# A vision tower on one core: the router's logit product four probability steps sooner, narrower and fewer idle products, two low parts on GpSimd

## The chip, the cores and the metric

The kernel runs on one core of a Trainium2 chip, in one launch. The metric is the device time in microseconds (us), median of several executions. The engines are TensorE (PE; its weight loads are listed apart as PEld), VectorE (DVE), ScalarE (ACT), GpSimd (POOL) and SyncE (SP, which here only issues transfers). PE's clock has two levels, 1.2 and 2.4 GHz; the profile lists the granted clock as a share of the higher.

## The reference

The input is 4 batch items of 64 channels, 128 times, 64 variables. Three stages follow, each added to a running token tensor of 4 x 1024 tokens x 64 channels:

```python
h = tok(x, W)                              # patches, FFT and projection as one product
h = h + ssm(layernorm(h))                  # conv, cumprod/cumsum scan, then a norm over ALL tokens (batch norm)
z = layernorm(h)
q, k = rope(rmsnorm(z) @ wq.T), rope(rmsnorm(z) @ wk.T)
y = softmax(causal(q @ k.T / sqrt(16))) @ v        # 4 heads, 2 key heads, 1024 tokens
z1 = z + y @ wo.T
flat = rmsnorm(z1)
probs = softmax(flat @ router_w.T)                 # 8 experts, the two best kept, renormalised
out = z1 + sum_e weights[e] * ((silu(flat @ w1[e].T) * (flat @ w3[e].T)) @ w2[e].T)
return h + out
```

## The kernel before, in words

Tokens stand along the free axis, channels along partitions, two batch items stacked (a *pair*; there are 2). Halves of 512 tokens are the unit of most elementwise work; `UNITS` is 4. Every engine's program is written out by hand and waits on semaphores.

**Batch product and norms.** After the state-space part, PE multiplies the sums over all tokens by a mean matrix (L1368, "the batch product"); it waits for two reductions on DVE (`tot_ready` at L1014, `vtot_ready` at L1016). Ahead of it stand four products of the two norm banks (L1340) and `HOLD_FOR[4]` idle products on zeros (L1235, 128 columns each), which compute nothing. From its result DVE and ACT derive a scale and a shift, PE centers all tokens (L1375), and the two norms, the query and key products and the rotations follow one from another.

**Rotations.** Six items: query pair 0 in two halves, key in two halves, query pair 1 in two halves. For each, DVE makes two products (L1055, L1056), POOL adds them (L541), ACT rounds the sum to the short float format (L748, `rot_high`), and DVE subtracts to get the low part (L1062, `rot_split`). SP stacks high and low parts into the operands of the attention for one batch item after another. POOL then blanks a tile (L578), adds the mixer's output to the token tensor in four halves (L582), and goes on to its work in the attention.

**Scores and probabilities.** A list of *slots* shares three PSUM banks (`slot % 3`). Most slots are *units*: score products of a block of 128 queries against up to 512 keys (L1476 adds the mask, L1482 multiplies), of which DVE takes the maximum (L1093). Other slots carry one step of the chain behind the attention: `turn` transposes the maxima of a half (L1457), `wo` and `var` make the output product and the variance of pair 0, `route` makes the router's logits of pair 0 (L1534, 8 products of 16 columns), `back` transposes the routing weights (L1539). A slot may start only when what stood three slots before it in the same bank has been read by DVE or ACT (`free_slot`). Slots are woven by the string `ORDER` with 96 *probability steps* (`p`; L1502, then ACT's exponential L850) and 48 *value groups* (`v`; L1518). `CHAIN_AT` says before which probability step each chain slot stands. Within `ORDER` the slots follow the steps, so naming another step moves the chain slot past units, steps and value groups, and moves by as much the work of ACT and DVE that is hung on that step: ACT's exponential of the logits (L796) stands two steps behind, DVE's choice of the two best (L1153 to L1175, 21 small instructions) four steps behind. After slots 10 to 22 (`HOLD_SLOTS`) PE makes one product of the identity with itself into bank 4 that nobody reads (L1396).

**Experts.** Once the list is through, PE makes the hidden products of batch item 0, expert pair 0, and so on: three products a term (L1558), silu on ACT (L884), a product on DVE (L1218), then the product back to 64 channels (L1633 to L1637), which DVE multiplies with the routing weights of each token (L1207). These are written to memory by SP after `back`, and read back broadcast (L446, L460). The first three hidden products stand ahead of the last words of `ORDER` (`EARLY_UPS`).

Of the kernel before, what the change touches and what calls it, by code (L numbers as in the profile page):

```python
# [19 lines left out]
ALU = mybir.AluOpType  # L20
ACT = mybir.ActivationFunctionType
AX = mybir.AxisListType
F32 = mybir.dt.float32
# [3 lines left out]
P = 128  # L27
# [19 lines left out]
TURNS = DUOS * DTURNS  # L47
LATE_MOVES = (1,)
HOLD = 8
HOLD_FOR = (3, 6, 8, 12, 4, 6)  # L50
VALUES_AT, HOLD_SCORES = 2, 24
HOLD_SLOTS = range(10, 23)
WARM = 12
# [41 lines left out]
TURN_LAG = 2  # L95
SPLIT_AT = 52
DEN_LAG = 9
CHAIN_AT = {('wo', 0, 0): 56, ('wo', 0, 1): 67, ('var', 0, 0): 68, ('var', 0, 1): 69, ('route', 0, 0): 81, ('back', 0, 0): 92}
ORDER = ("23s p 3s p s p 3s p 2s p 2s p s p 2s v 2s v s p 2s p 5s p s p 2s p s v 3s v s v 3s p 2s 2p 3s v p 3s p s p s "
# [6 lines left out]
def ring_plan(units, groups):  # L106
# [17 lines left out]
    for k in range(len(HALVES) - 1):  # L124
        dens.setdefault(last[k] + DEN_LAG - 1, []).append(k)
    for name, n in CHAIN_AT.items():
        side.setdefault(n, []).append(name)
# [27 lines left out]
def vit_tower(nc, x, tok_W, params_d, dft_d, rope_d, masks_d, w1_d, w3_d, w2_d, out):  # L155
# [12 lines left out]
    with ExitStack() as ctx:  # L168
# [3 lines left out]
        def sem(name):  # L172
            return ctx.enter_context(nc.semaphore(name))

        ps = ctx.enter_context(nc.psum_tensor("ps", [P, 8, HALF], F32))
# [11 lines left out]
        high = sb("high", [P, PAIRS, TOK], F32R)  # L187
        low = sb("low", [P, PAIRS, TOK], F32R)
# [11 lines left out]
        def par(name, rows=slice(0, P)):  # L200
            a, w = cols[name]
            return params[rows, a:a + w]
# [4 lines left out]
        def cut(t, c):  # L207

            return t[:, HALF * c:HALF * (c + 1)]
# [23 lines left out]
        prod_cos, prod_sin = tile(8), tile(9)  # L233
# [27 lines left out]
        shift, dist, var = small[:, 13:14], small[:, 14:15], small[:, 15:16]  # L261
# [20 lines left out]
        centered2 = sem("centered2"); sq2_ready = sem("sq2_ready"); var2_ready = sem("var2_ready")  # L282
        s2_ready = sem("s2_ready"); logs_ready = sem("logs_ready"); normed_ready = sem("normed_ready"); r_ready = sem("r_ready"); hr_ready = sem("hr_ready")
        rot_ready = sem("rot_ready"); rot_taken = sem("rot_taken"); rot_sum = sem("rot_sum")
        rot_high = sem("rot_high"); rot_split = sem("rot_split")
        v_ready = sem("v_ready"); v_placed = sem("v_placed"); v_blank = sem("v_blank")
        pads_blank = sem("pads_blank")
        keys_in = [sem(f"keys_in{b}") for b in range(BATCH)]; queries_in = [sem(f"queries_in{b}") for b in range(BATCH)]; max_staged = sem("max_staged"); max_placed = [sem(f"max_placed{i}") for i in range(2)]
# [31 lines left out]
        rot_items = [("q", 0, 0), ("q", 0, 1), ("k", 0, 0), ("k", 0, 1), ("q", 1, 0), ("q", 1, 1)]  # L320
# [63 lines left out]
        def _(sp):  # L384
# [77 lines left out]
                                     ).then_inc(gates_in[b][e // 2], 16)  # L462

            def late_operands(b):
                sp.wait_ge(rot_split, len(rot_items))
                stack_queries(sp, b)
                stack_keys(b)

# [36 lines left out]
        def _(pool):  # L505
# [32 lines left out]
            for i in range(len(rot_items)):  # L538
                pool.wait_ge(rot_taken, 2 * i + 2)
                a, b = cut(prod_cos, i % 2), cut(prod_sin, i % 2)  # L540
                pool.tensor_tensor(a, a, b, ALU.add).then_inc(rot_sum, 1)  # L541

            def parts_and_base(p):

# [29 lines left out]
                pool.wait_ge(w_rounded, 1)  # L574
                pool.tensor_tensor(w_low, w_raw, w_high.bitcast(F32), ALU.subtract).then_inc(w_split, 1)

            pool.wait_ge(rot_split, len(rot_items))
            pool.memset(rden, 1.0).then_inc(den_blank, 1)  # L578
            for u in range(UNITS):
                h = cut(H[:, u // 2, :], u % 2)  # L580
# [325 lines left out]
        def _(dve):  # L906
# [158 lines left out]
            for i in range(len(rot_items) + 1):  # L1065
                if i == 4:
                    low_part(i - 1)
                if i < len(rot_items):
                    if i >= 2:
                        dve.wait_ge(rot_split, i - 1)  # L1070
                    rotate(i)
                if i and i != 4:
                    low_part(i - 1)
                if i == 0:
                    both_norms(3)
                if i < 2:
                    layer_norm(2 * i)
                    layer_norm(2 * i + 1)
# [105 lines left out]
            for n in range(NSTEP):  # L1184
                for at in range(slots_until[n - 1] if n else 0, slots_until[n]):
                    kind, a, c = slots[at]
# [41 lines left out]
        def _(pe):  # L1228
# [114 lines left out]
            mixer_center(1, 1)  # L1343
            idle_products(HOLD_FOR[0])
            mixer_var(1, 1)
            idle_products(HOLD_FOR[1])
            mixer_in(1, 1)
            mixer_y(1, 0)
            idle_products(HOLD_FOR[2])
            mixer_ssm(1, 1)  # L1350
# [4 lines left out]
            pe.wait_ge(shift_ready, 1)  # L1355
            idle_products(HOLD_FOR[3], 5)
            mixer_y(1, 1)
# [5 lines left out]
            plain_part(3)  # L1363
            idle_products(HOLD_FOR[4], 2)

            pe.wait_ge(tot_ready, 2)
            pe.wait_ge(vtot_ready, 1)
            pe.matmul(ps[:, 5, 0:2], par("bn_mean"), both, start=True, stop=True).then_inc(bnmean_ready, 1)  # L1368
            idle_products(HOLD_FOR[5], 2)

# [3 lines left out]
            for u in range(UNITS):  # L1374
                pe.matmul(ps[:, norm_banks[u], :], scaled_center, cut(mix[:, u // 2, :], u % 2),  # L1375
                          start=False, stop=True).then_inc(centered2, 1)
# [13 lines left out]
                        if (u, j) == (UNITS - 1, 3):  # L1390
                            mm.then_inc(v_ready, 1)

            def hold_clock(bank, count):

                for _ in range(count):
                    pe.matmul(ps[:, bank, 0:P], par("ident"), par("ident"), start=True, stop=True)  # L1396

            pe.wait_ge(weights_scaled, 1)

# [207 lines left out]
            for at, (kind, n) in enumerate(pe_work):  # L1607
                if len(pe_work) - at in EARLY_UPS:
                    begin(EARLY_UPS.index(len(pe_work) - at))
                if kind == "slot":  # L1610
                    max_slot(n)
                    if VALUES_AT <= n < VALUES_AT + 2 * UNITS:
                        values(*divmod(n - VALUES_AT, 2))
                    if n in HOLD_SLOTS:
                        hold_clock(4, 1)
                elif kind == "prob":
                    prob_unit(n)
                else:
                    pv_group(n)
# [41 lines left out]
            for side, turn in pieces:  # L1661
                for blk in range(4):
                    pe.matmul(ps[:, blk, 0:P], acc[b % 2][:, side, P * blk:P * (blk + 1)], turn,  # L1663
                              start=side == 0, stop=False)
# [127 lines left out]
```

## Time and profile before

| | us |
|---|---|
| runs | 416.25, 412.79, 415.44 (median 415.44) |
| profiled execution, its own time | 410.86 |
| span of its trace (first to last instruction) | 409.1 |
| mean granted PE clock | 0.978 |
| busy PE, DVE, ACT, POOL | 381.7, 268.1, 216.3, 128.4 |

The profiled execution lies 4.6 us under the median of the runs; 1.8 us of it lie outside the span. All durations come from that one execution. Times in the trace count from the span's start. The experts' stage begins at about 266 us.

### The profile page before, as it was taken

The page shows a single profiled execution, that of the slowest core. Times are in us where ns is not written, and L with a number is a line of the kernel's source. Part 1 is how long each engine was busy: PE and PEld are TensorE (multiplying, and loading weights), DVE is VectorE, ACT ScalarE, POOL GpSimd, SP SyncE. Part 2 cuts the span into 40 slices and gives each one's busy share as a digit, 9 for nine tenths or more (in the row PEclk, how much of TensorE's full clock was granted, in tenths as well). Part 3 has the DMA queues.
Part 4 walks back from the last instruction along what each step waited for, and adds up shares of the span by engine and source line. Part 5 has one row for each costly group of instructions (what it writes and reads, how often), then busy time and mean ns, then how long its engine had stood idle before and what let it go on. Part 6 is the DMA issues. An engine that isn't in the chain of part 4 may idle for free. (4 is left out here: it accounts for less than half of the span.)

```text
span 409.1 us, 7502 instructions
## 1 busy us (share of the span) xinstructions
PE 381.7 (93%) x2888; PEld 207.5 (51%) x2888; DVE 268.1 (66%) x466; ACT 216.3 (53%) x331; POOL 128.4 (31%) x109
## 2 busy tenths in 40 slices
PE   7989997988799899999999989899898999999996
PEld 7744344553297444535435424354464554664654
DVE  0025677662987879998798575267597775576571
ACT  1127423538441524966876878594756353454350
POOL 1009961000552102130433264311345162072070
PEclk9999999999999979999999989699999999999999
DMA  7980000200172490000000005446209115700101
GB/s 256 435 349 2 2 2 0 103 2 1 22 176 65 113 216 20 14 2 14 4 14 2 16 14 126 103 157 203 66 0 198 35 33 190 222 3 2 26 2 26
DMA packets 15518, 33.10 MB, mean 81 GB/s; under 512 B 7084, under 2 KB 7340, under 8 KB 14972
## 3 DMA queue, kind: packets, MB, share of 16 engines
q1 hardware_dynamic: 11592, 30.47, 24.8%
q10 hardware_dynamic: 3892, 2.17, 1.8%
q8 instruction: 23, 0.38, 0.4%
q14 instruction: 11, 0.09, 0.1%
HBM read 21.35 MB, written 1.18 MB: 55 GB/s over the span
## 5 line engine op out<-in xcount | busy, mean ns | idle before, releaser
L1093 DVE TENSOR_REDUCE small<-ps 128x1 f32<-128x512 f32 (+3 forms) x160 | 92.3, 630 | 18.5 <-PE ps L1482 17.5
L850 ACT ACTIVATE early<-ps 128x1024 f32<-128x1024 f32 (+3 forms) x96 | 74.2, 809 | 40.5 <-PE ps L1502 39.2
L884 ACT ACTIVATE early<-ps 128x512 f32<-128x512 f32 x96 | 56.5, 599 | 61.5 <-PE ps L1558 54.4
L1558 PE MATMUL ps<-QT,KT 64*128 64x512 f32 x384 | 70.4, 410 | 1.9 <-ACT early L884 1.8
L1482 PE MATMUL ps<-KT,QT 64*128 64x512 f32 (+3 forms) x192 | 59.0, 414 | 0.9 <-DVE small L1093 0.3
L1558 PEld LDWEIGHTS ps<-QT,KT 64*128 64x128 f32 x384 | 38.2, 185 | 26.9 <-issue 17.2
L566 POOL TENSOR_SCALAR_AFFINE_SELECT early<-early 128x512 f32<-128x512 f32 x32 | 20.5, 640 | 97.0 <-ACT early L850 97.0
L1271 PE MATMUL ps<-work,params 128*128 128x512 f32 (+2 forms) x104 | 43.7, 615 | 7.0 <-DVE work L931 2.3
L1502 PE MATMUL ps<-QT,KT 64*128 64x512 f32 (+3 forms) x192 | 47.6, 408 | 1.8 <-ACT early L850 1.6
L1518 PE MATMUL ps<-early 128*32 128x512 f32 (+3 forms) x384 | 44.4, 542 | 0.3 <-ACT work L821 0.3
L1218 DVE TENSOR_TENSOR work<-early,ps 128x512 f32<-128x512 f32 x48 | 31.4, 682 | 14.0 <-ACT early L884 11.2
L1558 PE MATMUL ps<-QT,kparts 64*128 64x512 f32 x192 | 39.1, 390 | 0.0
L1207 DVE TENSOR_TENSOR work<-ps,early 128x512 f32<-128x512 f32 x32 | 20.6, 685 | 25.9 <-PE ps L1637 25.8
L1482 PEld LDWEIGHTS ps<-KT,QT 64*128 64x128 f32 x192 | 29.1, 190 | 15.2 <-DVE small L1093 14.0
L1502 PEld LDWEIGHTS ps<-QT,KT 64*128 64x128 f32 x192 | 23.7, 195 | 24.3 <-ACT early L850 15.4
L1265 PE MATMUL ps<-early,spec 64*64 64x256 f32 x512 | 29.9, 380 | 0.0
L1271 PEld LDWEIGHTS ps<-work,params 128*128 128x128 f32 (+2 forms) x104 | 13.8, 172 | 28.3 <-issue 12.4
L611 POOL TENSOR_TENSOR work<-work 128x512 f32<-128x512 f32 x8 | 10.3, 1290 | 50.8 <-DVE work L1207 50.2
L1265 PEld LDWEIGHTS ps<-early,spec 64*64 64x64 f32 x512 | 18.6, 133 | 13.8 <-issue 6.9
L1476 PE MATMUL ps<-masks 64*128 64x128 bf16 (+2 forms) x192 | 23.7, 221 | 1.8 <-DVE small L1093 1.3
L614 POOL TENSOR_TENSOR work<-work 128x512 f32<-128x512 f32 x14 | 18.1, 1291 | 16.2 <-DVE work L1207 15.1
L541 POOL TENSOR_TENSOR work<-work 128x512 f32<-128x512 f32 x6 | 8.3, 1395 | 46.0 <-DVE work L1056 46.0
(190 smaller groups left out, 607.5 us busy)
## 6 DMA issues: line engine op xcount, KB each, us to landing
early<-routing_weights SPq DMA_DIRECT2D x64, 128.0 KB, 3.1
early<-in_x SPq DMA_DIRECT2D x2, 2304.0 KB, 17.0
early<-in_x SPq DMA_DIRECT2D x2, 2048.0 KB, 13.5
QT<-high SPq DMA_DIRECT2D x16, 128.0 KB, 2.6
QT<-high SPq DMA_DIRECT2D x8, 256.0 KB, 4.8
QT<-low SPq DMA_DIRECT2D x8, 256.0 KB, 5.2
KT<-kparts SPq DMA_DIRECT2D x12, 128.0 KB, 2.6
work<-in_rope SPq DMA_DIRECT2D x2, 512.0 KB, 4.2
```

The costliest lines, as they stand in the source:

```text
L850: act.activation(PT[:, G % 4, 2 * a:2 * a + 2, 0:w], ps[:, bank:bank + 2, 0:w], ACT.Exp, scale=float(HD) ** -0.5).then_inc(probs_ready, 1)
L884: act.activation(silu1[:, n % 4, :], ps[:, n % 3, :], ACT.Silu).then_inc(silu_ready, 1)
L1093: dve.tensor_reduce(dst, src, AX.X, ALU.max).then_inc(maxed, 1)
L1207: dve.tensor_tensor(gated_y[u % 2][:, side, :], ps[:, 6 + side, :], gates[:, b % 2, 2 * q + side, :], ALU.mult).then_inc(gy_ready, 1)
L1218: dve.tensor_tensor(hid[n % len(hid)], silu1[:, n % 4, :], ps[:, 3 + n % 3, :], ALU.mult).then_inc(hid_ready, 1)
L1265: mm = pe.matmul(ps[CHAN * q:CHAN * (q + 1), 2 * g + half, 0:256], spec[rows, r, :], moving, start=r == 0, stop=r == PATCH - 1)
L1271: return pe.matmul(ps[rows, bank, :], lhsT, rhs, start=True, stop=True)
L1476: pe.matmul(at[:, :, keys], ident_of[rows, part, :], mask_ts[rows, part, keys].rearrange("p (h s) -> p h s", h=1) .broadcast_to([CHAN, nh, ...
L1482: mm = pe.matmul(ps[:, bank, at:at + ns * P], QT[rows, b, h // 2, P * tb:P * (tb + 1)], KT[rows, b, P * s0:P * (s0 + ns)], start=not diag, ...
L1502: mm = pe.matmul(ps[:, bank + g, 0:t1 - t0], KT[rows_of(g), b, P * j:P * (j + 1)], QT[rows_of(g), b, a, t0:t1], start=True, stop=True)
L1518: mm = pe.matmul(ps[32 * h:32 * h + 32, 7, t0 - HALF * half:HALF], V[:, b, j, h % 2, :], PT[:, G % 4, h, 0:t1 - t0], start=(j == 0), stop= ...
L1558: return pe.matmul(ps[:, bank, :], w[rows, q, i, :], cut(t[b], c)[rows], start=term == 0, stop=term == 2)
```

## The change

Four edits, apart from each other:

1. `HOLD_FOR[4]` goes from 4 to 0: no idle products between the plain parts of the norms and the batch product.
2. The 13 products behind the slots 10 to 22 have 32 moving columns instead of 128; their weights stay 128 x 128.
3. `route` stands before probability step 77 instead of 81.
4. The low parts of rotations 4 and 5 (the query's pair 1) are made on POOL, behind its six additions and ahead of the blank tile, instead of on DVE. What waited for all six on one semaphore waits for these two on a new one.

```diff
-HOLD_FOR = (3, 6, 8, 12, 4, 6)
+HOLD_FOR = (3, 6, 8, 12, 0, 6)
...
-CHAIN_AT = {('wo', 0, 0): 56, ..., ('route', 0, 0): 81, ('back', 0, 0): 92}
+CHAIN_AT = {('wo', 0, 0): 56, ..., ('route', 0, 0): 77, ('back', 0, 0): 92}
...
             def late_operands(b):
-                sp.wait_ge(rot_split, len(rot_items))
+                sp.wait_ge(late_split, 2)
...
+            for i in (4, 5):
+                kind, p, c = rot_items[i]
+                pool.wait_ge(rot_high, i + 1)
+                pool.tensor_tensor(cut(low[:, p, :], c), cut(prod_cos, i % 2), cut(high[:, p, :], c).bitcast(F32),
+                                   ALU.subtract).then_inc(late_split, 1)
...
-            pool.wait_ge(rot_split, len(rot_items))
+            pool.wait_ge(late_split, 2)
             pool.memset(rden, 1.0).then_inc(den_blank, 1)
...
-                if i and i != 4:
+                if i in (1, 2, 3):
                     low_part(i - 1)
...
-            def hold_clock(bank, count):
+            def hold_clock(bank, count, width=P):
                 for _ in range(count):
-                    pe.matmul(ps[:, bank, 0:P], par("ident"), par("ident"), start=True, stop=True)
+                    pe.matmul(ps[:, bank, 0:width], par("ident"), par("ident")[:, 0:width], start=True, stop=True)
...
                     if n in HOLD_SLOTS:
-                        hold_clock(4, 1)
+                        hold_clock(4, 1, 32)
```

The third edit moves instructions. On PE, near the end of the score units (`ps<-params,work 128x16` is the router's product, `KT,QT` a score unit, `QT,KT` probability steps of two rows each, `early` a value group, `ident_r,negmax` the last `turn`), before:

```order
L1482 MATMUL ps<-KT,QT 128x512
L1502 MATMUL ps<-QT,KT 128x512 x4
L1476 MATMUL ps<-masks 128x128
L1476 MATMUL ps<-masks 128x64
L1482 MATMUL ps<-KT,QT 128x512
L1518 MATMUL ps<-early 32x512 x4
L1502 MATMUL ps<-QT,KT 128x512 x4
L1518 MATMUL ps<-early 32x512 x4
L1502 MATMUL ps<-QT,KT 128x512 x2
L1457 MATMUL ps<-ident_r,negmax 8x128 x4
L1534 MATMUL ps<-params,work 128x16 x8
L1502 MATMUL ps<-QT,KT 128x512 x2
```

The same place of the change:

```order
L1487 MATMUL ps<-KT,QT 128x512
L1507 MATMUL ps<-QT,KT 128x512 x2
L1539 MATMUL ps<-params,work 128x16 x8
L1507 MATMUL ps<-QT,KT 128x512 x2
L1481 MATMUL ps<-masks 128x128
L1481 MATMUL ps<-masks 128x64
L1487 MATMUL ps<-KT,QT 128x512
L1523 MATMUL ps<-early 32x512 x4
L1507 MATMUL ps<-QT,KT 128x512 x4
L1523 MATMUL ps<-early 32x512 x4
L1507 MATMUL ps<-QT,KT 128x512 x2
L1462 MATMUL ps<-ident_r,negmax 8x128 x4
```

The router's product has moved ahead of a probability step, the last score unit, two value groups and the last `turn`; it is slot 170 instead of 172, so it takes over the bank that the last score unit had.

On ACT, at the same place (`spec<-spec 128x128` is the exponential of the logits, `early<-ps` those of the probability steps, `work<-work` a logarithm and an inverse of denominators), before:

```order
L850 ACTIVATE early<-ps 128x1024 x4
L778 ACTIVATE work<-work 128x512
L850 ACTIVATE early<-ps 128x1024
L828 ACTIVATE placing<-ps 8x512
L782 ACTIVATE work<-work 128x512
L850 ACTIVATE early<-ps 128x1024
L850 ACTIVATE early<-ps 128x2x384 x2
L796 ACTIVATE spec<-spec 128x128
```

The same place of the change:

```order
L855 ACTIVATE early<-ps 128x1024 x4
L783 ACTIVATE work<-work 128x512
L801 ACTIVATE spec<-spec 128x128
L855 ACTIVATE early<-ps 128x1024
L833 ACTIVATE placing<-ps 8x512
L787 ACTIVATE work<-work 128x512
L855 ACTIVATE early<-ps 128x1024
L855 ACTIVATE early<-ps 128x2x384 x2
```

The exponential of the logits now stands directly behind the logarithm L783, four exponentials sooner. DVE's order does not change there: the router's reduction already stood behind the last score unit.

On POOL, behind the additions of the rotations, in the change:

```order
L541 TENSOR_TENSOR work<-work 128x512 x6
L545 TENSOR_TENSOR low<-work,high 128x512 x2
L583 MEMSET work 128x1024
L587 TENSOR_TENSOR H<-H,mix 128x512 x4
```

The row L545 is new here; DVE lost its last `low<-work,high 128x512 x2`.

## Rows read from the trace of the kernel before

**Rows 1.** The page: each engine's busy time, its share of the span, its instructions.

```profile
PE 381.7 (93%) x2888; PEld 207.5 (51%) x2888; DVE 268.1 (66%) x466; ACT 216.3 (53%) x331; POOL 128.4 (31%) x109
```

**Rows 2.** Busy time by stretch: from:to, length, busy by engine, granted clock, transfers.

```profile
101.10:107.90 6.80, 3.92 (x12) 1.16 (x12) 6.72 (x11) 4.42 (x9) 2.80 (x2) 1.00 0.00 0
124.80:135.70 10.90, 10.90 (x68) 7.51 (x67) 7.39 (x15) 1.60 (x5) 0.62 (x1) 1.00 0.33 81
...
142.00:148.80 6.80, 6.80 (x30) 2.48 (x29) 4.36 (x8) 0.98 (x2) 0.64 (x1) 0.50 0.86 205
...
237.60:241.00 3.40, 2.28 (x24) 1.12 (x26) 3.37 (x5) 3.25 (x5) 3.40 (x3) 0.99 0.10 39
241.00:244.40 3.40, 3.40 (x20) 0.70 (x12) 2.32 (x4) 1.15 (x2) 2.12 (x2) 0.50 0.01 2
...
254.70:258.10 3.40, 1.56 (x20) 0.51 (x20) 3.01 (x9) 2.60 (x4) 1.27 (x2) 0.99 1.02 234
258.10:264.90 6.80, 6.77 (x30) 2.81 (x32) 0.00 (x0) 3.15 (x8) 1.29 (x3) 0.50 0.34 75
```

**Rows 3.** Timeline of PE around `back`: start, duration, what, [idle before <- releaser].

```profile
250.89 1.06 PE L1518 MATMUL ps<-early 128*32 128x512 f32 x8
...
255.84 0.42 PE L1518 MATMUL ps<-early 128*32 128x128 f32 x8
258.13 0.45 PE L1539 MATMUL ps<-params,spec 128*128 128x128 f32 x1 [1.87 <-DVE spec L1175]
...
260.52 1.93 PE L1518 MATMUL ps<-early 128*32 128x512 f32 x8
```

**Rows 4.** Timelines of DVE and ACT, from the router's logits to the experts.

```profile
257.70 0.29 DVE L1175 TENSOR_TENSOR spec<-spec 128x128 f32<-128x128 f32 x1
...
245.08 0.63 ACT L778 ACTIVATE work<-work 128x512 f32<-128x512 f32 x1
...
250.35 0.30 ACT L796 ACTIVATE spec<-spec 128x128 f32<-128x128 f32 x1
...
266.11 1.58 ACT L884 ACTIVATE early<-ps 128x512 f32<-128x512 f32 x3
```

**Rows 5.** Timeline of PE where `route` leaves and arrives.

```profile
238.35 0.72 PE L1502 MATMUL ps<-QT,KT 64*128 64x512 f32 x3
240.19 0.26 PE L1476 MATMUL ps<-masks 64*128 64x128 bf16 x2 [1.12 <-DVE small L1093]
...
245.58 1.91 PE L1534 MATMUL ps<-params,work 128*128 128x16 f32 x16
247.41 0.68 PE L1502 MATMUL ps<-QT,KT 64*128 64x512 f32 x4
```

**Rows 6.** Timeline of PE: one idle product of the score slots and what follows.

```profile
124.82 0.49 PE L1396 MATMUL ps<-params 128*128 128x128 f32 x2
125.24 0.26 PE L1476 MATMUL ps<-masks 64*128 64x128 bf16 x2
```

**Rows 7.** Timeline of PE and DVE around the batch product.

```profile
88.30 1.05 PE L1235 MATMUL ps<-work 128*128 128x128 f32 x8
...
88.43 0.16 DVE L1016 TENSOR_REDUCE small<-small 128x1 f32<-128x3 f32 x1 [0.69 <-ACT work L719]
...
89.19 0.28 PE L1368 MATMUL ps<-small,params 128*128 128x2 f32 x2
```

**Rows 8.** Timelines of DVE and POOL at the first units, and a later `negmax`.

```profile
119.72 6.81 DVE L1093 TENSOR_REDUCE small<-ps 128x2 f32<-128x256 f32 x12 [0.22 <-PE ps L1482]
...
119.56 0.96 POOL L578 MEMSET work<- 128x1024 f32 x1 [1.45 <-DVE low L1062]
120.47 4.96 POOL L582 TENSOR_TENSOR H<-H,mix 128x512 f32<-128x512 f32 x4
...
126.56 0.18 DVE L1108 TENSOR_SCALAR negmax<-small 128x16 fp32r<-128x16 f32 x1
...
241.97 1.20 DVE L1108 TENSOR_SCALAR negmax<-small 128x16 fp32r<-128x16 f32 x1
```

More of the change, by code:

```diff
@@ L97 @@
 DEN_LAG = 9
-CHAIN_AT = {('wo', 0, 0): 56, ('wo', 0, 1): 67, ('var', 0, 0): 68, ('var', 0, 1): 69, ('route', 0, 0): 81, ('back', 0, 0): 92}
+CHAIN_AT = {('wo', 0, 0): 56, ('wo', 0, 1): 67, ('var', 0, 0): 68, ('var', 0, 1): 69, ('route', 0, 0): 77, ('back', 0, 0): 92}
 ORDER = ("23s p 3s p s p 3s p 2s p 2s p s p 2s v 2s v s p 2s p 5s p s p 2s p s v 3s v s v 3s p 2s 2p 3s v p 3s p s p s "
@@ L284, in vit_tower @@
         rot_ready = sem("rot_ready"); rot_taken = sem("rot_taken"); rot_sum = sem("rot_sum")
-        rot_high = sem("rot_high"); rot_split = sem("rot_split")
+        rot_high = sem("rot_high"); rot_split = sem("rot_split"); late_split = sem("late_split")
         v_ready = sem("v_ready"); v_placed = sem("v_placed"); v_blank = sem("v_blank")
```

## The prediction

> **What bounds the kernel now.** I read the page first. PE is busy for 93% of the span, the others for at most 66% [rows 1]. So every edit has to be read at PE: what PE does there, what it waits for, and at which clock it runs.
>
> Second, the table by stretches [rows 2]. Its column of the granted clock: 142.0 to 148.8, 241.0 to 244.4 and 258.1 to 264.9 us stand at 0.50, that is 1.2 GHz; all else at 2.4. Ahead of the last two PE was idle for a third and for more than half of the stretch (2.28 of 3.40 and 1.56 of 3.40 us busy). But 101.1 to 107.9 has PE busy for only 3.92 of 6.80 us and keeps the full clock, so idle time alone doesn't settle it.
>
> Third, the timelines at the places of the four edits. `back` on PE starts at 258.13 after 1.87 us in which PE waits for DVE's last routing instruction, which ends at 257.99 [rows 3, 4]. This is the longest wait of PE behind the scores, and the clock falls right as it ends. A value group of the same shape takes 1.93 us at half clock and 1.06 at full [rows 3], a ratio of 1.82.
>
> **Edit 1, batch product.** The idle products start at 88.30 and the batch product at 89.19, while the reduction it needs ended at 88.59 (88.43 + 0.16) [rows 7]. The products therefore cost the difference, less what a release takes. With 0.15 us for that, the batch product starts at about 88.75: -0.4 us. Everything behind it up to the first scores is one chain of results, so I count it in full. Bounds: 0 (the release takes as long) and -0.6 (release at once).
>
> **Edit 2, narrow products.** In the stretch 124.8 to 135.7 PE is busy for all of 10.90 us and DVE for 7.39 [rows 2]: PE sets the pace, and DVE waits for each unit. One idle product takes 0.42 us from its start to the next instruction's [rows 6]. It has 2 records. The nearest narrow product is the router's: 16 records of 16 columns on 128 x 128 weights in 1.83 us (245.58 to 247.41), 0.114 each [rows 5], so 0.23 for two. Bounds per product are 0 and 0.42 - 0.23 = 0.19; over 13 products, 0 and -2.5 us. The router's records run in a row of 16, while here each product stands alone between products of another kind, and its weights have to be loaded all the same; so I take half, 0.1 each: -1.3. Behind the last one PE again waits for DVE, and I let 0.3 be lost there: -1.0 us.
>
> **Edit 4, low parts.** DVE gives up two subtractions that end before its first maximum. That maximum starts at 119.72 and was released by PE, after 0.22 us of waiting [rows 8]; PE's score itself waits for none of DVE's low parts. The cover for DVE is thus PE, and nothing is gained: 0. POOL gets two instructions more, each like an addition of its four (4.96 us for four, 1.24 each [rows 8]): 2.5 us. Of these 2.5, 1.45 lie where POOL now waits for DVE's last low part before it blanks the tile [rows 8], so its additions end 1.05 later than at 125.43, near 126.5; the operands of batch items 2 and 3 and POOL's first masks are wanted only after 130. What is late next is small: DVE's `negmax` at 126.56 then runs close to POOL's last addition. The same instruction took 0.18 us there and 1.20 at 241.97, with POOL adding beside it [rows 8]. I take 0, since the `turn` that reads it comes on PE only 0.8 us later; the bound is +0.4.
> The Trainium skill, "SBUF — State Buffer", section "Who interferes with whom", says that DVE and GpSimd share a pair of ports under an exclusive lock, so that the second to start waits for the whole instruction of the first; by it this term would be +0.4 instead of 0. The row of 1.20 us agrees.
>
> **Edit 3, the router.** (a) Its new place. PE now waits 1.12 us before the last unit, till 240.19, for a bank that DVE has to read [rows 5]. In the change the router's product inherits this very bank, one probability step sooner (some 0.35 us of work). So PE waits there 1.4 to 1.5 us: +0.3. The 1.83 us of the product itself only change place. PE, now free for `back` at 256.26, is free at 256.6.
> (b) The routing choice. ACT takes the logits' exponential behind its logarithm, which ends now at 245.71; but that logarithm and the steps ahead of it come later by the router's 1.83 us on PE, by 0.3, and by about 0.9 because part of it falls into the stretch at half clock [rows 2]: 248.7. The exponential then ends at 249.0 instead of 250.65 [rows 4], 1.65 us sooner, and DVE's chain behind it ends at 256.3. `back` finds it done, by a margin of only 0.3. So `back` starts near 256.6 instead of 258.13: -1.5 us. Bounds: 0 (chain drawn out by POOL's work) and -1.9.
> (c) The clock behind it. If PE no longer stands still for 1.87 us I expect it to keep 2.4 GHz. The 6.77 us busy between 258.1 and 264.9 would then take 3.7, a gain of 3.1. Not all of it arrives. From `back` to ACT's first silu at 266.11 [rows 4] are 7.98 us. About 2.5 of them are ACT's own (a logarithm and an inverse, 0.63 each like L778, and a table load) and don't shrink; the other 5.5 go with PE and shrink to 3.0; and I leave 0.6 for the denominators' transfer, which no PE clock shortens. That makes 256.6 + 3.0 + 0.6 + 2.5 = 262.7, 3.4 us sooner, of which the clock gives 1.9. Bounds 0 and -3.1.
> The routing weights' way over memory starts 1.5 us sooner or more, while the first use moves by 3.4; it has more than that to spare.
>
> **Sum.** -0.4 - 1.0 + 0 - 1.5 - 1.9 = **-4.8 us**. Against the profiled execution's own 410.86 that is 406.1. The runs' median lies 4.6 us higher, and I apply the same difference to it: 415.44 - 4.8 = **410.6 us**. The experts' stage behind 266 us is PE's at full clock, and I expect it only to shift.
>
> **Rivals.**
> *A, the clock falls sooner among the units.* The narrow products leave PE with less work per slot; the stretch 142.0 to 148.8 shows that half clock begins where slots have no such product. One more stretch like 241.0 to 244.4 costs 3.4 - 3.4 / 1.82 = 1.5 us, two of them 3.0: 412.1 to 413.6. For it: nothing idles in 124.8 to 135.7 now, and the clock is full. Against: 101.1 to 107.9, with PE idle for 2.9 of 6.8 us at full clock [rows 2].
> *B, the stall stays or the clock falls anyway.* The margin in (b) is 0.3 us. If the choice is late by a microsecond, or if the waits around 240 and 253 are enough for the clock to fall, (c) is lost and some or all of (b): 412.5 to 414.0.
> *C, slower.* The narrow products lose the clock for the whole of the units' stretch. By the ratio, 10.9 us of PE's work cost 0.8 x 10.9 = 8.7 more at half clock, and the 6.3 us up to 142.0 at most another 5.0; the other gains stay. From 11.2 us of such work on, the loss of 9.0 outweighs the gain of 4.8 by over 1%: 419.3 to 424.3.
> The Trainium skill, "TensorE: Matmul & The Clock Gate", part "The HAM clock gate", says that the throttled clock is the default and that activity of the array releases it. By this rule the edits 1 and 2, which take away activity and nothing else, point to A and C. The three half-clock stretches agree with it, and 101.1 to 107.9 speaks against a strict reading; hence the chances below.
> *D, nothing.* The runs before differ by 0.8% among each other, and clock stretches that are not tied to these places could hide it all: 414 to 416.
>
> **Chances.** Forecast 58% (408.5 to 412.5), A 17%, B 12%, C 8%, D 5%. About 1% is what a measurement of this kernel can tell from no change; the limits are 411.3 and 419.6. Faster: 40 of the forecast's 58 (410.6 is near the limit), 4 of B, 2 of A: 0.46. Slower: C, and 2 for mishaps in A and D: 0.10. Same: the rest, 0.44. The range has to take in A and B above and, below, the whole of (c) and of edit 2 (-1.2 and -1.5 more): 406.5 to 415.0.
>
> **What would show it.** Right if `back` has no wait of over 0.4 us ahead of it and the stretch behind it is at 1.00; if the idle products of the slots are followed 0.3 to 0.35 us after their start; if the batch product stands about 0.45 us behind the plain parts; if DVE's first maximum is still released by PE. Wrong if the clock is at 0.50 anywhere between 120 and 140, if ACT or PE waits for DVE behind the new place of the router, or if ACT's first silu doesn't come sooner with `back`.

## The result and the profile after

The changed kernel takes **423.18 us** (median of four runs, 420.74 to 427.24), the kernel before 415.85 (median of four, 412.79 to 417.13): a ratio of 1.021 [1.014, 1.028]. Every ratio here and below uses only the executions within 1.5% of the fastest one of the same kernel, so it can differ from the quotient of the medians beside it. The time lies above the whole range that was predicted, and close to the upper end of rival C. Its profiled execution took 422.94 us, with a span of 421.2 and a mean granted clock of 0.947.

The page of the change, line of busy times and the granted clock in 40 slices of the span (10.5 us each):

```profile
PE 391.7 (93%) x2880; PEld 216.5 (51%) x2880; DVE 266.0 (63%) x464; ACT 216.2 (51%) x331; POOL 130.8 (31%) x111
...
PEclk9899999999995559999989988999999999999999
```

PE is busy 10.0 us longer than in [rows 1], with 8 fewer instructions; its share is the same 93%. The row `PEclk` says why: slices of 5 where the score units stand alone. The stretches, in the columns of [rows 2]:

```profile
101.10:107.90 6.80, 4.64 (x14) 1.42 (x14) 5.88 (x10) 5.84 (x11) 1.38 (x2) 1.00 0.00 0
124.00:127.00 3.00, 3.00 (x47) 2.61 (x45) 2.86 (x6) 1.01 (x4) 3.00 (x4) 1.00 0.40 93
127.00:157.70 30.70, 30.68 (x126) 18.90 (x125) 17.76 (x33) 6.82 (x11) 3.38 (x5) 0.50 0.39 96
246.40:249.90 3.50, 2.07 (x23) 1.19 (x21) 3.47 (x6) 2.60 (x4) 3.31 (x3) 0.99 0.13 42
249.90:256.70 6.80, 6.80 (x29) 3.77 (x28) 2.04 (x6) 1.21 (x2) 2.26 (x2) 0.50 0.00 1
256.70:269.10 12.40, 10.26 (x86) 3.51 (x85) 7.24 (x19) 11.15 (x18) 4.46 (x6) 1.00 0.47 100
269.10:276.00 6.90, 6.58 (x60) 2.82 (x56) 0.00 (x0) 3.52 (x8) 1.90 (x3) 1.00 0.70 154
```

Half clock lasts 30.7 us from 127.0, where it was 6.8 us from 142.0. PE was not idle in it (30.68 of 30.70). Around the router it lasts 6.8 us, where it was 3.4. Behind `back` it is gone (269.1 to 276.0 at 1.00), as forecast.

The table divides the difference of the two traces by milestones, in us of the span. The first score is PE's first product with the mask; `p0` and `p76` are probability steps; "first down" is the first product of 64 rows by which the experts go back to 64 channels (L1636 before; those of L1633 start 1.9 us earlier).

| | to first score | to p0 | to p76 | to `back` | to first down | to the end |
|---|---|---|---|---|---|---|
| before | 119.12 | 16.62 | 102.22 | 20.17 | 15.39 | 135.6 |
| change | 120.54 | 21.91 | 104.57 | 22.08 | 15.92 | 136.2 |
| difference | +1.4 | **+5.3** | +2.4 | **+1.9** | +0.5 | +0.6 |

The first column holds a stretch at half clock from 10.9 to 14.3, ahead of every edit, which the profiled execution of before doesn't have. Such stretches come in some executions of several of the kernels below, before's own runs in the experiments reach from 407.95 to 425.74 us, and so only the medians decide what an edit is worth: the two traces lie 12.1 us apart, the medians 7.3. The +2.4 holds the rest of the half clock, from `p0` at 142.5 to 157.7, and a stretch from 215.7 to 219.1; before had 142.0 to 148.8.

**Edits 1 and 4.** PE of the change at the batch product:

```profile
88.40 1.88 PE L1345 MATMUL ps<-H,params 128*128 128x512 f32 x4
90.54 0.35 PE L1373 MATMUL ps<-small,params 128*128 128x2 f32 x2 [0.27 <-DVE small L1021]
```

From the norm parts to the batch product it is 2.14 us, before 2.60: 0.46 sooner. DVE's first row of maxima is still released by PE, after a longer wait than the 0.22 of [rows 8], and its `negmax` runs undisturbed:

```profile
121.14 6.76 DVE L1098 TENSOR_REDUCE small<-ps 128x2 f32<-128x256 f32 x12 [2.99 <-PE ps L1487]
127.94 0.18 DVE L1113 TENSOR_SCALAR negmax<-small 128x16 fp32r<-128x16 f32 x1
```

**Edit 2.** PE among the units, at full clock, where the clock falls, and 8 us later (`params` 128x32 is the idle product):

```profile
126.24 0.41 PE L1401 MATMUL ps<-params 128*128 128x32 f32 x2
126.58 0.26 PE L1481 MATMUL ps<-masks 64*128 64x128 bf16 x2
...
127.11 0.63 PE L1401 MATMUL ps<-params 128*128 128x32 f32 x2
127.67 0.50 PE L1481 MATMUL ps<-masks 64*128 64x256 bf16 x2
...
135.83 0.67 PE L1487 MATMUL ps<-KT,QT 64*128 64x384 f32 x1
136.43 0.63 PE L1401 MATMUL ps<-params 128*128 128x32 f32 x2
...
137.74 0.63 PE L1401 MATMUL ps<-params 128*128 128x32 f32 x2
```

The first narrow product is followed 0.34 us after its start, where the wide one of [rows 6] took 0.42. From the second on it takes 0.56, and a unit of 384 columns with its product comes every 1.31 us (136.43 to 137.74). Before, the same units came every 0.86 us:

```profile
130.89 0.49 PE L1396 MATMUL ps<-params 128*128 128x128 f32 x2
...
131.75 0.49 PE L1396 MATMUL ps<-params 128*128 128x128 f32 x2
```

**Edit 3.** PE from the router to `back`:

```profile
247.43 0.39 PE L1507 MATMUL ps<-QT,KT 64*128 64x512 f32 x1
249.25 3.08 PE L1539 MATMUL ps<-params,work 128*128 128x16 f32 x16 [1.43 <-DVE small L1098]
252.26 0.79 PE L1507 MATMUL ps<-QT,KT 64*128 64x512 f32 x2
...
260.14 0.44 PE L1507 MATMUL ps<-QT,KT 64*128 64x384 f32 x2 [1.11 <-ACT early L855]
...
262.01 0.44 PE L1507 MATMUL ps<-QT,KT 64*128 64x384 f32 x2 [0.44 <-ACT early L855]
...
265.76 0.73 PE L1507 MATMUL ps<-QT,KT 64*128 64x512 f32 x4 [0.43 <-ACT early L855]
...
267.43 0.44 PE L1507 MATMUL ps<-QT,KT 64*128 64x384 f32 x2 [0.15 <-ACT early L855]
...
269.10 0.33 PE L1544 MATMUL ps<-params,spec 128*128 128x128 f32 x1
```

`back` has no wait ahead of it any more. But count the brackets: 1.43 + 1.11 + 0.44 + 0.43 + 0.15 = 3.56 us. Before, the same piece of the program had 1.12 at the last unit, 0.43 and 0.15 at probability steps, and 1.87 at `back`: 3.57 us. The stall was not removed, it stands at other places, and the part at the router now has 6.8 us at half clock behind it.

DVE's choice and ACT's way to the first silu:

```profile
266.77 0.29 DVE L1180 TENSOR_TENSOR spec<-spec 128x128 f32<-128x128 f32 x1
```

```profile
275.41 0.63 ACT L783 ACTIVATE work<-work 128x512 f32<-128x512 f32 x1 [2.54 <-DMA work<-work]
...
278.01 1.58 ACT L889 ACTIVATE early<-ps 128x512 f32<-128x512 f32 x3
```

The choice is done at 267.06, 2.0 us ahead of `back`, not 0.3. Counted from `p76` it is not early at all: 20.04 us, before 20.03. ACT's exponential of the logits ends 12.1 us behind `p76`, before 12.7, and DVE's choice behind it takes 7.9 us instead of 7.3. Yet the silu comes 8.91 us behind `back`, where it was 7.98: ACT now waits 2.54 us for the denominators' transfer. SyncE's queue shows what stands ahead of it:

```profile
262.15 0.53 SPq L440 DMA_DIRECT2D QT<-high  x1
...
269.20 1.20 SPq L441 DMA_DIRECT2D QT<-low  x1
270.51 1.70 SPq L433 DMA_DIRECT2D work<-work  x1
```

Eight transfers of tokens, 256 KB each, are issued directly ahead of the denominators' 128 KB, which take 4.9 us from issue to landing. Whether the tokens are the reason is tested by e4.

### The profile page after: what moved, and what is told of

Read it like the earlier page. It is cut to its first block and busy times, and to the rows that moved or that the text cites. A ratio compares the mean times of both kernels' runs of the same rounds, so it can differ in the third digit from the quotient of the medians.

```text
span 421.2 us, 7486 instructions
## 1 busy us (share of the span) xinstructions
PE 391.7 (93%) x2880; PEld 216.5 (51%) x2880; DVE 266.0 (63%) x464; ACT 216.2 (51%) x331; POOL 130.8 (31%) x111
## 5 line engine op out<-in xcount | busy, mean ns | idle before, releaser
L1487 PE MATMUL ps<-KT,QT 64*128 64x512 f32 (+3 forms) x192 | 64.4, 451 | 0.3
L1507 PE MATMUL ps<-QT,KT 64*128 64x512 f32 (+3 forms) x192 | 51.1, 425 | 3.4 <-ACT early L855 3.1
L1563 PEld LDWEIGHTS ps<-QT,KT 64*128 64x128 f32 x384 | 37.9, 184 | 29.8 <-issue 19.9
L1523 PE MATMUL ps<-early 128*32 128x512 f32 (+3 forms) x384 | 43.3, 531 | 0.3 <-ACT work L826 0.3
L1487 PEld LDWEIGHTS ps<-KT,QT 64*128 64x128 f32 x192 | 32.5, 211 | 15.2 <-DVE small L1098 13.5
L1507 PEld LDWEIGHTS ps<-QT,KT 64*128 64x128 f32 x192 | 25.2, 201 | 25.1 <-ACT early L855 17.7
L1481 PE MATMUL ps<-masks 64*128 64x128 bf16 (+2 forms) x192 | 25.2, 233 | 0.5 <-ACT work L792 0.2
```

Source lines behind the costliest of these rows:

```text
L1481: pe.matmul(at[:, :, keys], ident_of[rows, part, :], mask_ts[rows, part, keys].rearrange("p (h s) -> p h s", h=1) .broadcast_to([CHAN, nh, ...
L1487: mm = pe.matmul(ps[:, bank, at:at + ns * P], QT[rows, b, h // 2, P * tb:P * (tb + 1)], KT[rows, b, P * s0:P * (s0 + ns)], start=not diag, ...
L1507: mm = pe.matmul(ps[:, bank + g, 0:t1 - t0], KT[rows_of(g), b, P * j:P * (j + 1)], QT[rows_of(g), b, a, t0:t1], start=True, stop=True)
L1523: mm = pe.matmul(ps[32 * h:32 * h + 32, 7, t0 - HALF * half:HALF], V[:, b, j, h % 2, :], PT[:, G % 4, h, 0:t1 - t0], start=(j == 0), stop= ...
L1563: return pe.matmul(ps[:, bank, :], w[rows, q, i, :], cut(t[b], c)[rows], start=term == 0, stop=term == 2)
```

## Experiments

Theory 1: the narrow products alone cost the time, by the clock; edit 3 is about neutral, since its waits come back elsewhere; 1 and 4 are small gains. Theory 2: the clock stretch is a matter of the execution or of the other edits, and the width matters little. The diffs are against the kernel named; each ratio is to before, with its 95% interval.

**e1_wide_again**, the change with wide products (edits 1, 3, 4):

```diff
-                        hold_clock(4, 1, 32)
+                        hold_clock(4, 1)
```

> The changed kernel with edit 2 undone: the 13 idle products behind the slots 10 to 22 have 128 columns again; edits 1, 3 and 4 stay. Theory 1 (the narrow products lost the clock among the units): the 30.7 us at half clock from 127.0 on are gone or back to the 6.8 us of before, and the time is 411 to 415 us, some 9 us under the changed kernel's 423. Theory 2 (another of the edits did it, the missing idle products ahead of the batch product or the busier GpSimd): half clock begins near 127 here too, and the time stays at 419 to 424.

Measured: 417.16 us against 413.26, 1.008 [1.004, 1.013]. That is slower than the 411 to 415 expected of theory 1, because the other three edits together cost time instead of gaining it. The units stand at full clock again:

```profile
124.00:135.00 11.00, 11.00 (x76) 7.62 (x73) 7.70 (x15) 1.83 (x5) 2.31 (x2) 1.00 0.30 70
240.70:247.60 6.90, 6.90 (x33) 3.80 (x36) 2.03 (x6) 1.41 (x2) 2.24 (x2) 0.51 0.00 1
```

PE is busy all the time here as in the change, and the clock is 1.00 against 0.50: what differs is the width. The same holds over all 14 traces: in the seven with wide products the first fall of the clock among the units comes at 141.4 us or later, in the seven with narrow ones, with 64 columns or with none it comes between 127.0 and 132.7. The second row is the stretch at the router, which stays. From `p76` to first down it is 37.31 us (before 35.56), and ACT waits 1.91 us for the denominators.

**e2_narrow_only**, before with edit 2 alone:

```diff
-                        hold_clock(4, 1)
+                        hold_clock(4, 1, 32)
```

> The kernel before with edit 2 alone (32 columns instead of 128). Theory 1: half clock from about 127 for 20 to 31 us, and 422 to 426 us, slower than the whole change by what its other edits bring. Theory 2: the clock stays, and the time is that of before less up to 1.4 us, 413 to 416. In both the spacing from an idle product's start to the next instruction at full clock is 0.34 us as in the changed kernel (0.42 before).

Measured: 418.39, 1.015 [1.011, 1.019]; by the ratio that is 6.1 us. Half clock from 132.7 to 156.6; first score to `p0` takes 20.2 us, before 16.6. The edit is slower by itself; the time lies between the two theories' ranges, but the half clock is theory 1's.

**e3_route_only**, before with edit 3 alone:

```diff
-... ('route', 0, 0): 81, ...
+... ('route', 0, 0): 77, ...
```

> The kernel before with edit 3 alone (the router ahead of step 77). My forecast was -3.4 us, from the wait of 1.87 us ahead of the transpose and the half clock behind it. Rival, read from the trace of the changed kernel: both go, but ACT's first silu doesn't come sooner by as much, because the logarithm ahead of it waits for the denominators' transfer (2.54 us idle in the changed kernel, 4.9 us from issue to landing); then only 0.5 to 1.5 us are won, 414 to 415 us against 415.9, and from the end of the value group ahead of the transpose to the first silu it is 8.9 us instead of 9.85.

Measured: 416.17, 1.004 [1.000, 1.008]. Half clock at 243.8 to 250.6; `p76` to `p92` 22.28 us (before 20.55, change 22.34), and to first down 37.38. So the pattern around the router is edit 3's alone. No gain is left; the rival had 0.5 to 1.5 us.

**e4_tokens_split** takes e1 and moves half of the tokens' transfers behind the last denominators', to test the wait of 1.91 us:

```diff
-            def tokens(p):
+            def tokens(p, items=(0, 1)):
...
-                for b in (2 * p, 2 * p + 1):
+                for b in [2 * p + i for i in items]:
...
-                move(k)
+                if move is tokens:
+                    tokens(k, (0,))
+                else:
+                    move(k)
...
             denominators(LATE)
+            tokens(0, (1,))
...
+                if n == 10:
+                    dve.wait_ge(tok_in[1], 64)
```

> The kernel of e1_wide_again, and the transfers of batch item 1's tokens (4 of 8, 1 MB) are issued behind the first gates and the last denominators instead of ahead of the denominators of half 6. If the denominators' transfer is slow because it queues behind the tokens', it lands about 2.5 us after its issue instead of 4.9, ACT's wait of 2.5 us shrinks to 0.5 or less, and the time is 1.5 to 2.5 us under e1_wide_again. If its 4.9 us are its own, nothing changes (within 0.5 us).

Measured: 415.96, 1.003 [0.999, 1.007]. ACT has the denominators in time:

```profile
267.83 0.63 ACT L787 ACTIVATE work<-work 128x512 f32<-128x512 f32 x1
...
270.44 1.58 ACT L893 ACTIVATE early<-ps 128x512 f32<-128x512 f32 x3
...
279.99 0.63 ACT L787 ACTIVATE work<-work 128x512 f32<-128x512 f32 x1 [3.12 <-DMA work<-work]
```

From `back` to the silu it is 6.26 us, 2.0 less than e1's 8.27, and the same in the traces of e8, e9 and e11, which have the split too. The queue behind the tokens is what held ACT. But the wait has only moved: at the next denominators, where ACT waited 0.14 us in e1, it waits 3.12 us, and PE 3.09 behind it. The three others have the late wait as well: 1.56 us in e8, 3.59 in e9, 2.04 in e11. From first down to the end they take 138.3, 141.8 and 139.3 us, e1 136.5; e4 itself takes 143.3, in an execution of 422.48 us with 6.8 us at half clock from 282.6.

**e5_width64** and **e6_width32_twice**, before with products of 64 columns, and with two of 32 in each place (twice the weight loads):

```diff
-                        hold_clock(4, 1)
+                        hold_clock(4, 1, 64)      # e5
+                        hold_clock(4, 2, 32)      # e6
```

> The kernel before with 64 columns instead of 128 in the 13 idle products. Theory 1a (what counts is the columns that PE streams): between the two others, so a shorter stretch at half clock than the 23.9 to 30.7 us of the narrow kernels, or a later start of it than 127 to 133; time 414 to 418 us. Theory 1b (a threshold that 64 columns meet): clock like before, half only from about 142 for 6.8 us, and the spacing of an idle product falls from 0.42 to about 0.37 us, so 413 us or less.

> The kernel before with two products of 32 columns behind each of the 13 slots instead of one of 128: 64 columns in all, as e5_width64, but twice its weight loads, and about 0.57 us of PE's time per slot instead of 0.37. If streamed columns alone hold the clock, it falls as in e5_width64 or sooner, since the same columns are spread over more time. If PE's weight loads or its being occupied hold it, the clock stays full up to 142 as before, and the time is that of before plus at most 13 x 0.15 = 2 us.

Measured: e5 417.56, 1.013 [1.004, 1.021], half clock 130.3 to 154.2; e6 425.31, 1.031 [1.023, 1.039], half clock 127.4 to 161.6, the slowest kernel of all. In e6 a slot's two products take 0.57 us at full clock and 0.99 at half:

```profile
126.82 0.63 PE L1396 MATMUL ps<-params 128*128 128x32 f32 x4
127.39 0.33 PE L1476 MATMUL ps<-masks 64*128 64x128 bf16 x2
...
128.23 1.06 PE L1396 MATMUL ps<-params 128*128 128x32 f32 x4
129.22 0.50 PE L1476 MATMUL ps<-masks 64*128 64x256 bf16 x2
```

So neither more weight loads nor more of PE's time hold the clock at this place; of the forms tried only the 128-column product did.

**e7_edits_1_and_4**, the change without edits 2 and 3:

```diff
-... ('route', 0, 0): 77, ...
+... ('route', 0, 0): 81, ...
...
-                        hold_clock(4, 1, 32)
+                        hold_clock(4, 1)
```

> The kernel before with edits 1 and 4 alone (no idle products ahead of the batch product, two low parts on GpSimd). By the traces so far the batch product starts 0.46 us sooner and nothing else changes: 0.3 to 0.6 us under before, within its noise. Rival: the missing idle products or GpSimd's later additions cost 1.5 us or more somewhere (e1_wide_again was 0.84% slower and e3_route_only 0.44%), and then this kernel is 1.5 to 2.5 us slower than before.

Measured: 414.06, 0.992 [0.987, 0.997]. By this ratio it is a gain of 0.8%, where a trace shows 0.46 us, and with e3's +0.4% it doesn't add up to e1's +0.8%. But the ratio rests on five of the eleven runs: the fastest, 407.89, puts the other six over the 1.5%. The medians of all runs are 414.06 against 414.16, no gain; by the same medians e3 is at +0.7% and e1 at +0.9%, which nearly adds up. So a gain of edits 1 and 4 is not shown.

**e8_route78_split**, before with `route` at 78 and e4's split, one step later than the change:

```diff
-... ('route', 0, 0): 81, ...
+... ('route', 0, 0): 78, ...
```

> The kernel before with the router ahead of step 78 (behind the last score unit and a value group, so that it doesn't take over the bank PE waits for), and with the transfers of batch item 1's tokens behind the first gates as in e4_tokens_split. Expected: PE's wait ahead of the last unit stays at 1.1 us instead of 1.4; the transpose doesn't wait, or under 0.5 us; the clock behind it stays; ACT's logarithm doesn't wait for the denominators' transfer. 2 to 4 us under before if the stretch at half clock behind the units is the 3.4 us of before; no gain if it is 6.8 us again and PE waits for ACT behind it as it did for 1.1 and 0.4 us in the changed kernel.

Measured: 417.12, 1.005 [1.000, 1.010]. Half clock from 244.0 to 254.2 around the router, longer than at 77. No gain.

**e9_fill_wait**, e4 with the router's wait filled by wide idle products, once probability step 76 has its operands:

```diff
+                if kind == "route":
+                    pe.wait_ge(probs_ready, 76)
+                    hold_clock(5, 5)
```

> The kernel of e4_tokens_split (edits 1, 3 and 4, wide products, tokens split) with five idle products of 128 columns (into a bank of probability step 77, which is free) in the wait of 1.4 us ahead of the router's product. If PE's standing still there is what makes the clock fall from there on for 6.8 us, it doesn't fall or for 3.4 us only; from probability step 76 to step 92 it takes 19 to 20.5 us instead of 22.3, and the time is 1.5 to 3 us under e4_tokens_split and 1 to 3 under before. If the clock falls anyway (router's product itself, waits for ACT), nothing changes: 22.3 us and the time of e4_tokens_split.

Measured: 414.66, 1.002 [0.998, 1.007], no gain over e4's 1.003 that the runs can tell. At the place itself it works:

```profile
238.40 1.38 PE L1407 MATMUL ps<-params 128*128 128x128 f32 x10
239.91 1.96 PE L1548 MATMUL ps<-params,work 128*128 128x16 f32 x16
...
247.87 0.45 PE L1516 MATMUL ps<-QT,KT 64*128 64x384 f32 x2 [1.13 <-ACT early L859]
...
249.74 0.44 PE L1516 MATMUL ps<-QT,KT 64*128 64x384 f32 x2 [0.43 <-ACT early L859]
```

The router's product takes 1.96 us instead of 3.08, no half clock stands between 237 and 260, and first down comes 32.44 us behind `p76`, 3.1 sooner than before. The two waits for ACT stay at full clock (1.13 and 0.43), so they are not the clock's doing. The exponential and the choice now end 9.2 and 17.1 us behind `p76`, 2.9 us sooner each than in the change. The gain is then given back: from first down to the end e9 takes 141.8 us against 135.6. ACT, and PE behind it, in e9:

```profile
273.12 0.63 ACT L787 ACTIVATE work<-work 128x512 f32<-128x512 f32 x1 [3.59 <-DMA work<-work]
```

```profile
276.38 0.79 PE L1572 MATMUL ps<-QT,KT 64*128 64x512 f32 x2 [3.59 <-ACT early L893]
```

The next denominators' transfer is now the late one, by 3.59 us; PE waits for it in full, and from 274.8 to 281.6 it has half clock: 3.6 us and about 3.1 for the clock (6.8 - 6.8 / 1.82) are about the 6.2 us. This is the late wait of e4, so the split of the tokens brings it and not the filled wait.

**e10_no_products**, before without the 13 products:

```diff
-                    if n in HOLD_SLOTS:
-                        hold_clock(4, 1)
```

> The kernel before without the 13 idle products behind the slots 10 to 22. Theory (streamed columns hold the clock): half clock from about 127 to 133 on as in the narrow kernels. But without the products' 0.42 us (or their two weight loads at half clock, 0.5 us) a unit takes about 0.8 us even at half clock, so that the first probability step comes near 135 to 136 us as before, not at 141 to 142, and the kernel is within 1% of before. If it is as slow as the narrow ones (418), the cost sits in the rest of the stretch at half clock, not in the products themselves.

Measured: **405.58** against 412.86, 0.982 [0.974, 0.990]. It is 1.8% faster than the kernel that holds its clock here, although the clock falls at 129.9; three runs, but e11 repeats the gain with five. It was expected within 1% of before. Stretch, PE and DVE of e10:

```profile
129.90:147.00 17.10, 16.77 (x75) 9.78 (x75) 14.18 (x26) 5.78 (x9) 1.90 (x3) 0.50 0.64 159
```

```profile
130.93 0.34 PE L1476 MATMUL ps<-masks 64*128 64x128 bf16 x2
131.08 0.67 PE L1482 MATMUL ps<-KT,QT 64*128 64x384 f32 x1
131.39 0.34 PE L1476 MATMUL ps<-masks 64*128 64x128 bf16 x2
131.55 0.67 PE L1482 MATMUL ps<-KT,QT 64*128 64x384 f32 x1
131.86 0.34 PE L1476 MATMUL ps<-masks 64*128 64x128 bf16 x2
```

```profile
121.32 6.58 DVE L1093 TENSOR_REDUCE small<-ps 128x2 f32<-128x256 f32 x12 [0.22 <-PE ps L1482]
...
129.58 5.78 DVE L1093 TENSOR_REDUCE small<-ps 128x2 f32<-128x512 f32 x10 [0.39 <-PE ps L1482]
```

A unit comes from PE every 0.46 us at *half* clock (130.93, 131.39, 131.86), against 0.86 at full clock with its idle product. DVE needs 0.58 a unit (5.78 for ten) at this place and 0.55 (6.58 for twelve) earlier at full clock: the units go at DVE's pace in both, and PE's clock costs nothing there. First score to `p0` takes 11.9 us instead of 16.6. From `p0` to `p76` it is 0.9 us more, with 14.4 us at half clock instead of 6.8. The trace gains another 1.5 us between `p76` and `back` and 1.4 behind it, where it has no half clock at the router and 3.4 us of it at `back` instead of 6.8. The trace of e5, slower by its products of 64 columns, gains 1.5 and 1.0 us at the same places, so these are not shown to be the missing products' own. The spacing also shows more than the product's own 0.42 us. In the change 0.60 us pass from the start of a score product of 384 columns to the idle product behind it, also at half clock (135.83 to 136.43); in e10 only 0.31 pass to the next unit (131.08 to 131.39), while the product is listed with 0.67. Score products have 64 rows and overlap one another; the idle product has 128.

The Trainium skill, "TensorE: Matmul & The Clock Gate", Part 3, on packing small matmuls, says that matmuls in different row groups run at once in the array and that weight loads overlap only where the row group differs. The units of one block take the two halves of the rows in turn, and the spacing of e10's rows agrees. An idle product of 64 rows was not run, so this share of the cost is read from spacing alone.

**e11_together**, e9 without the 13 products:

> The kernel of e9_fill_wait (edits 1, 3 and 4, tokens split, the router's wait filled) without any of the 13 idle products. If the two gains are apart from each other: the first probability step comes 12 us behind the first score instead of 16.6, the clock is full from the router to the experts, and the time is 1.8% (e10_no_products) plus up to 0.8% under before, 403 to 406 us. If what is won among the units is given back later, by denser waits for DVE or by half clock at the router, 407 to 411.

Measured: 408.21 against 415.50, 0.984 [0.978, 0.990]: e10's gain, and nothing from the rest. Here PE waits 2.06 us where e9 waited 3.59, and from first down to the end it takes 139.3 us, e10 135.6.

**e12_change_no_products**, the change without the narrow products:

> The changed kernel with its 13 narrow products removed, nothing else. If the narrow products are what made it slow (they keep their weight loads and waste PE's time at a clock they don't hold), it falls from 423 by 8 to 12 us to 409 to 415, with half clock from about 130 for 17 us as in e10_no_products. If the half clock itself is the cost, it stays at 419 or more.

Measured: 414.13 against 415.50, 1.000 [0.995, 1.004]. Against the change's 1.021 this prices the narrow products at about 2.1%, some 9 us. Against e10's 0.982 it prices edits 1, 3 and 4 together at about 1.8%; its router has the wait of 1.45 us and half clock from 242.9 to 249.8, and its first down comes at 276.86 instead of 268.30. With wide products (e1) the same three cost 0.8%, half as much. The traces say where, not why: against e10, e12 takes 2.9 us more from `p0` to `p76`, 2.5 to `back` and 3.4 to first down, with half clock also from 205.4 to 212.2 and from 270.2 to 273.7.

## Why the prediction was wrong

**Edit 2, the step that failed.** The price of a narrow product at full clock was right (0.34 us, the forecast's 0.3 to 0.35), and the term of -1.0 us rested on it. It holds for one product: from the second on the clock was down. What failed is that this term put the cost of a lost clock at nothing. Alone the edit costs +6.1 us (e2), and taking the narrow products out of the change gives back some 9 (e12). The mechanism was rival C, given 8%, and its time, 419.3 to 424.3, held the 423.18. Its working counted 8.7 to 13.7 us for the clock, too much, and left the forecast's whole gain of 4.8 us standing, which did not come. These two errors work against each other, so that its range holds the time is in part luck. The row used against it, 101.1 to 107.9 at full clock with PE idle for 2.9 of 6.8 us, has no narrow products and no score units; it told nothing of the units' stretch. The working of A and C looked at how much PE has to do per slot and at whether it idles; e6 gives PE more to do per slot than before and has the longest stretch at half clock, so neither tells where the clock holds.

The forecast also didn't ask what the idle products are worth at all. "PE sets the pace" was read from [rows 2] and was true, but because of these products: without them DVE does (e10).

**Edit 3.** (a) The wait at the new place was right, 1.43 us for 1.4 to 1.5. Missing was what follows it: 6.8 us at half clock instead of 3.4 (about 1.5 us by the ratio of [rows 3]), and 1.11 + 0.44 us of waits for ACT. Even the 3.4 us are not in every execution: with the router at 81 the traces of before and e7 have them (`p76` to `back` 20.2 us), those of e2, e5, e6 and e10 have none (18.7). Before, the router's 1.83 us on PE stood behind the last `turn` and gave ACT that time; the move took the cover away. This is read from the order of the rows, not tested. The forecast said of these 1.83 us that they "only change place". (b) The exponential was forecast 1.65 us sooner and came 0.5 sooner, counted from `p76`; the choice came no sooner. That it is done 2.0 us ahead of `back`, not 0.3, is because PE itself came late. The term -1.5 fell: `p76` to `back` took 1.9 us more, not 1.5 less. e9 shows the cause, the half clock behind the router's wait: without it the exponential comes 3.5 us sooner than before. (c) The clock behind `back` stayed full, as said. But the term -1.9 let 0.6 us for the denominators' transfer, which cost 2.54; `back` to silu became 0.9 longer. e4 shows that wait as the queue's, and e9 and e11 show that the clock at the router is the idle wait's. Together the edit measured +0.4% (e3), forecast -3.4 us.

**Edits 1 and 4.** The batch product came 0.46 us sooner, forecast 0.4. The low parts cost nothing that a trace shows: DVE's first maximum is released by PE, and `negmax` took 0.18 us, so the bound of +0.4 us was not reached. That was close: POOL's last addition ended 0.02 us ahead of `negmax`, and in e12, where it ends 0.19 us behind its start, `negmax` took 0.23 us. The runs of e7 spread too far to show a gain of 0.4 us.

The signs listed as showing it right all came true at their places, though the narrow products only at the first. Two signs listed against it came true as well: half clock between 120 and 140, and ACT's first silu no sooner with `back` (31.0 us behind `p76`, before 28.2).

**Open**: whether edits 1 and 4 gain anything that runs can tell, why edits 1, 3 and 4 cost more without idle products than with them, why the half clock at the router comes in some executions with `route` at 81 and not in others, and why it lasts longer with `route` at 78. Why 128 columns hold the clock here and 64 don't is open too.

## What to carry to other kernels

Price work that holds a clock against its absence, not only against a cheaper form: compare the slot without it, at half clock, with the pace of the engine that takes the results. When moving work earlier, list who was catching up behind it (here ACT's exponentials) and add up the waits between two fixed points of the program; a stall that is gone at one place and back at three others shows only in the sum. And when a chain comes sooner, look at the queue of its transfers: here a load of 128 KB stood behind 2 MB, and moving half of these away made the next such load late.

## What was not expected of the hardware

- Among the units, PE was busy 30.68 of 30.70 us and the granted clock was 0.50 with idle products of 32 columns; with 128 columns it was 1.00 until 141.4 us at the least. One product of 64 columns or two of 32 kept it no better (half clock for 23.9 and 34.1 us).
- Score products of 64 rows followed one another every 0.46 us at half clock, while each is listed with 0.67 us; with a 128-row product between them a unit took 1.31 us, of which that product's own were 0.56.
- A wait of 1.43 to 1.46 us at the router was followed by 6.8 us at half clock in all five traces that have it; with ten records of idle products in its place (1.38 us in e9) there was none, in both traces.
